# The MLP stage of a four-layer graph network: second weights centred on the chip, batch-statistics operations for the variances, and the residual sum moved to GpSimd

**Profile.** How to read it: one execution, slowest core, us unless ns; L and a number is a source line. 1 busy time by engine, 2 the same in 40 slices (tenths; PEclk the granted TensorE clock), 3 DMA queues, 4 the chain that set the end, 5 groups by cost and what they waited for, 6 DMA issues and landing times. The chain is left out here.

```text
span 6974.6 us, 101652 instructions
## 1 busy us (share of the span) xinstructions
PE 3372.9 (48%) x20244; PEld 2691.1 (39%) x20246; DVE 3693.6 (53%) x8446; ACT 2149.6 (31%) x5684; POOL 3628.9 (52%) x3958
## 2 busy tenths in 40 slices
PE   5476666754556555535677703332233352233322
PEld 3466556652445445424333303232232232232222
DVE  6566666666555556557777789432232322232333
ACT  2455555532555555533444408300000010000001
POOL 0555555532555555501566605166666636666664
PEclk8677887776666666657898855656655675665665
DMA  4454445543333333311211100211111121111111
GB/s 143 135 151 147 149 148 152 153 136 98 105 108 108 109 107 109 109 57 35 69 59 58 48 5 0 85 43 44 45 45 45 44 90 53 43 45 45 45 45 50
DMA packets 371343, 569.67 MB, mean 82 GB/s; under 512 B 87034, under 2 KB 247948, under 8 KB 370700
## 3 DMA queue, kind: packets, MB, share of 16 engines
q0 software_dynamic: 140272, 311.94, 15.6%
q1 hardware_dynamic: 230940, 256.45, 11.1%
HBM read 509.24 MB, written 58.86 MB: 81 GB/s over the span
## 5 line engine op out<-in xcount | busy, mean ns | idle before, releaser
L826 POOL DMA_INDIRECT ring<-kv_table,idx x1568 | 1503.4, 959 | 1075.7 <-DMA ring<-kv_table,idx 652.5
L2164 POOL DMA_INDIRECT rows_in<-rel_table,idx x1568 | 1485.7, 948 | 799.7 <-DMA rows_in<-rel_table,idx 408.3
L1343 PE MATMUL ps_s<-rows_in,onehot 128*128 x3520 | 720.7, 390 | 1629.8 <-SPq L2180 1390.2
L1343 PEld LDWEIGHTS ps_s<-rows_in,onehot 128*128 128x128 f32 x3520 | 674.7, 295 | 1675.9 <-issue 1674.6
L1370 DVE TENSOR_TENSOR acc<-acc,ps_s 128x128 f32 x880 | 250.0, 284 | 1454.6 <-PE ps_s L1343 1437.2
L959 PE MATMUL ps_s<-pv,lent 128*128 128x136 f32 x3520 | 826.5, 389 | 106.8 <-DVE acc L1018 106.3
L959 PEld LDWEIGHTS ps_s<-pv,lent 128*128 128x128 f32 x3520 | 711.4, 282 | 144.5 <-DVE acc L1018 132.9
L1352 DVE TENSOR_SCALAR onehot<-iota_row,dloc_e,ewn_e 128x128 f32<-128x128 f32 x1772 | 548.6, 358 | 196.8 <-issue 176.5
L1035 DVE TENSOR_TENSOR key<-ps_q,key 128x528 f32<-128x528 f32 x440 | 306.6, 706 | 644.3 <-ACT pv L915 367.6
L914 ACT COPY key<-ring 128x256 f32 x880 | 352.7, 401 | 753.9 <-PE ps_s L959 382.0
L1797 POOL DMA_INDIRECT from_src<-score_table,idx x432 | 424.3, 982 | 236.1 <-issue 111.2
(11 more groups left out here) (340 smaller groups left out, 4971.1 us busy)
## 6 DMA issues: line engine op xcount, KB each, us to landing
dl_row<-dloc_slots SPq DMA_DIRECT2D x132, 640.0 KB, 3.9
eb<-in_edge_attr SPq DMA_DIRECT2D x440, 128.0 KB
ring<-kv_table,idx POOLq DMA_INDIRECT x1568
rows_in<-rel_table,idx POOLq DMA_INDIRECT x1568, 2.5
flags<-flag_rows SPq DMA_DIRECT2D x88, 168.0 KB
rel_table<-y_out SPq DMA_DIRECT2D x14, 1024.0 KB, 4.3
lo_row<-lo_rows SPq DMA_DIRECT2D x44, 256.0 KB, 4.1
rel_table<-y_out SPq DMA_DIRECT2D x14, 768.0 KB, 3.6
```

Of the source, the lines that this page charges most:

```text
L826: pool.indirect_dma_start(ring3[:, s % (2 * RING), :], None, kv_table, bass.IndirectOffsetOnAxis(ap=idx[:, s:s + 1], axis=0))\
L1343: last_mm = pe.matmul(to, one(n, j), ring_rows(places[m], j), start=(j == 0), stop=(j == 1))
L2164: pool.indirect_dma_start(rows3[:, t, :], None, table, bass.IndirectOffsetOnAxis(ap=idx[:, t:t + 1], axis=0))\
```

**Old kernel.**

| what | us |
| --- | --- |
| median of 3 runs | 6979.37 (6979.01 to 6992.54) |
| the profiled execution, its own time | 6976.4 |
| its span in the trace | 6974.6 |
| MLP stage: first group's b2 sum (L1622) starts | 3122.33 |
| MLP stage: last VectorE operation ends | 3262.05 |

**Task.**

```python
h = jax.nn.silu(out @ W1 + b1)          # out: [N, 256], W1: [256, 256]
h = h @ W2 + b2                         # W2: [256, 128]
h = _layer_norm(h, ln_gamma, ln_beta)   # (h - mu) * rsqrt(var + 1e-5) * gamma + beta
return x + h
...
x = _layernorm(x + _L1_gnn_ref(...), axis=-1)
```

**Patch.** Four things change, all in this stage.

- The second weights and b2 are centred once, at the stage's start: from each row of W2 and from b2 the mean over the 128 outputs is taken away, by five small VectorE operations (`prepared`). h is then centred when it comes out of the product, and the first norm subtracts no mean.
- `norm_group` becomes `norm_factors`: per window a `bn_stats` and a `bn_aggr` (seven of each per norm) give mean and variance, ScalarE takes the root with eps as its bias, VectorE the reciprocal.
- The 896-wide products with the factor and with gamma become seven `scalar_tensor_tensor` of 128 columns; the second norm's subtraction and scaling become seven `tensor_scalar` of 128 columns.
- GpSimd makes `base` = 2x + beta in two operations and in two buffers in turn; VectorE's sum with x (L1630) goes. The wait of `base` for VectorE becomes `normed.at(g - 1)`, from the third group on. The loops of GpSimd and VectorE over the groups are written out.

```diff
+        def norm_factors(dve, link, y3, stats, mean_var, factor, measured, rooted, n):
+            for w in range(G):
+                last = dve.bn_stats(stats[:, w * 6:(w + 1) * 6], y3[:, w, :])
+            link(last)
+            for w in range(G):
+                last = dve.bn_aggr(mean_var[:, 2 * w:2 * w + 2], stats[:, w * 6:(w + 1) * 6])
+            link(last)
+            dve.sem_inc(measured.sem, 1)
+            dve.wait_ge(rooted.sem, rooted.at(n))
+            link(dve.reciprocal(factor[:, :], factor[:, :]))
...
-                base = sb(done, "base", [P, G * D])
+                base = sb(done, "base", [P, 2 * G * D])
...
-                        with pool.Fori(0, NG) as g:
-                            pool.wait_ge(turned.sem, turned.at(g * 2))
-                            pool.wait_ge(based.sem, based.at(g))
+                        def bases(g, k, first):
+
+                            if not first:
+                                pool.wait_ge(turned.sem, turned.at(g * 2))
+                                pool.wait_ge(based.sem, based.at(g))
                             pool.tensor_copy(xg[:, 0:GD], x[:, bass.ds(g * GD, GD)]).then_inc(got_x.sem, 1)
                             pool.wait_ge(got_x.sem, got_x.at(g + 1))
-                            pool.wait_ge(normed.sem, normed.at(g))
-                            pool.tensor_tensor(grouped(base), xg[:, 0:GD].rearrange("p (g c) -> p g c", g=G),
-                                               by_window(beta_b), ALU.add).then_inc(based.sem, 1)
+                            if g > 1:
+                                pool.wait_ge(normed.sem, normed.at(g - 1))
+                            pool.tensor_tensor(base2[:, k, :], xg[:, 0:GD], xg[:, 0:GD], ALU.add).then_inc(doubled.sem, 1)
+                            pool.wait_ge(doubled.sem, doubled.at(g + 1))
+                            both = base2[:, k, :].rearrange("p (g c) -> p g c", g=G)
+                            pool.tensor_tensor(both, both, by_window(beta_b), ALU.add).then_inc(based.sem, 1)
...
-                            act_e.wait_ge(needed.sem, needed.at(n))
-                            act_e.activation(squares[:, :], squares[:, :], ACT.Sqrt).then_inc(ready.sem, 1)
+                            act_e.wait_ge(measured.sem, measured.at(n))
+                            act_e.activation(factor[:, :], mean_var[:, 1::2], ACT.Sqrt, bias=eps[:, :]).then_inc(rooted.sem, 1)
...
+                        pe.wait_ge(prepared.sem, PREPARED)
...
+                            norm_factors(dve, link, y3, stats, mean_var, factor, measured, rooted, g * 2 + 1)
+                            for w in range(G):
+                                last = dve.scalar_tensor_tensor(y3[:, w, :], y3[:, w, :], factor[:, w:w + 1], gamma_b[:, :],
+                                                                ALU.mult, ALU.mult)
+                            link(last)
                             dve.wait_ge(based.sem, based.at(g + 1))
-                            dve.tensor_tensor(y[:, :], y[:, :], base[:, :], ALU.add).then_inc(normed.sem, 1)
+                            dve.tensor_tensor(y[:, :], y[:, :], base2[:, g % 2, :], ALU.add).then_inc(normed.sem, 1)
                             dve.wait_ge(normed.sem, normed.at(g + 1))
-                            link(dve.tensor_tensor(y[:, :], y[:, :], x[:, bass.ds(g * GD, GD)], ALU.add))
+                            norm_factors(dve, link, y3, stats, mean_var, factor, measured, rooted, g * 2 + 2)
+                            to = grouped_at(x, g)
+                            for w in range(G):
+                                last = dve.tensor_scalar(to[:, w, :], y3[:, w, :], mean_var[:, 2 * w:2 * w + 1], factor[:, w:w + 1],
+                                                         ALU.subtract, ALU.mult)
+                            link(last)
```

More of the change, by code:

```diff
@@ L1500, in mlp_layer @@
                 ht = sb(done, "ht", [P, 2 * G * D])
-                base = sb(done, "base", [P, G * D])
+                base = sb(done, "base", [P, 2 * G * D])
                 y = sb(done, "y", [P, G * D])
-                sq = sb(done, "sq", [P, G * D])
-                sums, squares = sb(done, "sums", [P, G]), sb(done, "squares", [P, G])
+                stats = sb(done, "stats", [P, 6 * G])
+                mean_var, factor = sb(done, "mean_var", [P, 2 * G]), sb(done, "factor", [P, G])
+                w2_mean, b2_mean, eps = sb(done, "w2_mean", [P, 2]), sb(done, "b2_mean", [P, 1]), sb(done, "eps", [P, 1])
                 ps_x = pb(done, "ps_x", [P, 1024])
@@ L1510, in mlp_layer @@
                                         "ml_made", "ml_added", "ml_chain", "ml_based", "ml_normed"))
-                needed, ready = signal("ln_needed"), signal("ln_ready")
+                prepared, doubled, measured, rooted = (signal("ml_" + n) for n in ("prepared", "doubled", "measured", "rooted"))
                 GD = G * D
                 HALF = GD // 2
-                LINKS = 16
+                PREPARED, LINKS = 5, 8
+                base2 = base[:, :].rearrange("p (k n) -> p k n", k=2)
                 by_window = lambda t: t[:, :].unsqueeze(1).to_broadcast([P, G, D])
@@ L1533, in _ @@
                         pool.wait_ge(loaded.sem, 16 * 8)
-                        with pool.Fori(0, NG) as g:
-                            pool.wait_ge(turned.sem, turned.at(g * 2))
-                            pool.wait_ge(based.sem, based.at(g))
+                        def bases(g, k, first):
+                            if not first:
+                                pool.wait_ge(turned.sem, turned.at(g * 2))
+                                pool.wait_ge(based.sem, based.at(g))
                             pool.tensor_copy(xg[:, 0:GD], x[:, bass.ds(g * GD, GD)]).then_inc(got_x.sem, 1)
                             pool.wait_ge(got_x.sem, got_x.at(g + 1))
-                            pool.wait_ge(normed.sem, normed.at(g))
-                            pool.tensor_tensor(grouped(base), xg[:, 0:GD].rearrange("p (g c) -> p g c", g=G),
-                                               by_window(beta_b), ALU.add).then_inc(based.sem, 1)
+                            if g > 1:
[4 more added lines that the diff above has]
+                            pool.tensor_tensor(both, both, by_window(beta_b), ALU.add).then_inc(based.sem, 1)
+                        for g in range(NG):
+                            bases(g, g % 2, g == 0)
                     @block.scalar
@@ L1618, in _ @@
                         dve.wait_ge(loaded.sem, 16 * 8)
-                        with dve.Fori(0, NG) as g:
+                        prep = chain(dve, prepared)
+                        prep(dve.memset(eps[:, :], EPS))
+                        w2_3 = w2[:, :].rearrange("p (k c) -> p k c", k=2)
+                        prep(dve.tensor_reduce(w2_mean[:, :], w2_3, AX.X, ALU.add))
+                        prep(dve.scalar_tensor_tensor(w2_3, w2_mean[:, :].unsqueeze(2).to_broadcast([P, 2, D]), -1.0 / D, w2_3,
+                                                      ALU.mult, ALU.add))
@@ L1620, in _ @@
+                        prep(dve.tensor_reduce(b2_mean[:, :], b2_b[:, :], AX.X, ALU.add))
+                        prep(dve.scalar_tensor_tensor(b2_b[:, :], b2_mean[:, :].to_broadcast([P, D]), -1.0 / D, b2_b[:, :],
+                                                      ALU.mult, ALU.add))
+                        assert prep.count[0] == PREPARED
+                        y3 = grouped(y)
+                        for g in range(NG):
                             link = chain(dve, chained, g * LINKS)
@@ L1621, in _ @@
                             dve.wait_ge(made.sem, made.at(g + 1))
-                            dve.tensor_tensor(grouped(y), ps_y[:, 0:GD].rearrange("p (g c) -> p g c", g=G),
+                            dve.tensor_tensor(y3, ps_y[:, 0:GD].rearrange("p (g c) -> p g c", g=G),
                                               by_window(b2_b), ALU.add).then_inc(added.sem, 1)
                             dve.wait_ge(added.sem, added.at(g + 1))
-                            norm_group(dve, link, grouped(y), grouped(sq), sums, squares, grouped(y), needed, ready, g * 2 + 1)
@@ L1626, in _ @@
-                            link(dve.tensor_tensor(grouped(y), grouped(y), by_window(gamma_b), ALU.mult))
+                            norm_factors(dve, link, y3, stats, mean_var, factor, measured, rooted, g * 2 + 1)
[3 more added lines that the diff above has]
+                            link(last)
@@ L1627, in _ @@
                             dve.wait_ge(based.sem, based.at(g + 1))
-                            dve.tensor_tensor(y[:, :], y[:, :], base[:, :], ALU.add).then_inc(normed.sem, 1)
+                            dve.tensor_tensor(y[:, :], y[:, :], base2[:, g % 2, :], ALU.add).then_inc(normed.sem, 1)
                             dve.wait_ge(normed.sem, normed.at(g + 1))
-                            link(dve.tensor_tensor(y[:, :], y[:, :], x[:, bass.ds(g * GD, GD)], ALU.add))
```

(8 more changed lines are left out.)

**After the run.** Run time went down by 0.7%.

The kernel after takes 6931.88 us, the median of four runs (6930.22 to 6945.31); beside it the kernel before took 6979.19 (6977.30 to 6992.54). The ratio is 0.993, with a 95% interval of 0.9917 to 0.9943: faster by about 47 us. The forecast was 6932, within 6920 to 6948.

The account below looks back on a forecast made before the run. A chain through VectorE, GpSimd and TensorE, 20.92 us a group, was taken to bound the stage. After: 5 x 13.6 + 12.9 + 12.3 = 93.2 us instead of 139.7, 46.5 less, so 6932 us for the whole, range 6920 to 6948.

Parts of the forecast that it names:

- The two buffers: GpSimd's `base` in this stage: needed almost two groups later, so that it leaves the chain.
- the chain: Path per group before: VectorE to its sum, GpSimd's `base` and copy, TensorE's turn and `ps_y`; 20.92 us, the whole period.
- The rival in which GpSimd stays in the chain: The stage, as if the second buffer gave no room: 19.8 us a group, 131 in all, whole 6970; chance 0.03.
- stretched ones in five groups: Sign in VectorE's closing operations: stretched in the first five groups, 1.88 us in the last two.
- The hold: VectorE's seven closing operations wait for GpSimd's second sum, from 10.35 until 11.7 us, so the group ends at 13.6.
- the round of ScalarE and TensorE: From hidden products to hidden products, through Silu, table loads, root, copies and turn: 12.9 us, deciding only the sixth period.
- the rival without a hold: VectorE's closing operations not held, so the round decides: stage 89.7 us, 50.0 less, whole 6928; chance 0.20.
- The price of the statistics: VectorE's `bn_stats` 0.23 us apart and `bn_aggr` 0.10, seven of each with gaps: 2.53 us a set.
- the lower bounds: Least spacing on VectorE: `bn_stats` 0.20 us as a plain pass over 128 columns, `bn_aggr` 0.09 as the smallest operation.
- The sum: The stage's seven groups: five periods of 13.6, one of 12.9, last group 12.3, together 93.2 us instead of 139.7.
- At no cost: Centring the weights, some 2 us at the stage's start, and GpSimd's sum with x are covered; centring uncovered costs 2 to 5.
- the rival with the lower one: TensorE at its lower clock (1.2 GHz) throughout the stage: 24.8 us a group, 161 in all, whole 7000; chance 0.02.

Follow-up runs that it names:

- e1: The kernel after with one buffer for `base` again, so each `base` waits for the group before; stage 116.0 us, whole 7001.04 us.
- e2: The kernel after with the old 896-wide norm passes and uncentred weights, keeping two buffers and GpSimd's second sum; stage 126.5 us, whole 7017.44 us.
- e5: The kernel after with ScalarE's loop over the groups written out; stage 86.64 us, whole 6974.89 us against 7028.13 for the kernel before.
- e3: The kernel after with the second sum with x back on VectorE and one sum on GpSimd, still two buffers; stage 89.85 us, whole 6987.36 us.
- e6: e5 with the hidden products ordered by halves, those on the turned x first; stage 88.47 us, whole 6962.84 us.

**Why the prediction was right, and where it was not.**

**The two buffers** did what the working says: GpSimd left the chain, and e1 puts it back. The rival in which GpSimd stays in the chain is out (131 us for the stage).

**What decides a period** was named wrongly. The step that failed is "I take them as held until 11.7, so that the group ends at 11.7 + 1.91 = 13.6 us". The hold exists (e2, e5), but in this kernel it costs 0.06 us in the first group, whose closing operations take 1.94, and nothing after that: they take 1.88 or 1.89 in all the others, where the prediction named stretched ones in five groups as its sign. First, GpSimd's sums end at 3149.69, 10.9 us into the group and not 11.7: VectorE's sum with `base` ends earlier, and x + x took 1.68 us instead of 2.07. Second, the closing operations don't stand ready at 10.35. The working gave each root with its reciprocal 0.57 us, as before; but ScalarE makes the second root behind the four Silu and a table load, and VectorE waited 1.69 us for it. Both come at 10.9. So the round of ScalarE and TensorE decides from the second group on, forecast at 12.9 and measured at 12.81 to 12.90: this is the rival without a hold (89.7 us for the stage, measured 88.4), by another reason than that rival gave. The first period, 12.54, is e5's held one: its closing operations end 1.62 us behind GpSimd's sum. e5 divides the two: take a load out of the round, and the hold is there at once.

**The price of the statistics** was too high. The groups by line after, shapes apart (busy us, mean ns of one, idle before):

```profile
L1458 DVE BATCH_NORM_STATS2 stats<-y 128x6 f32<-128x128 f32 x98 | 20.3, 279 | 0.5
L1461 DVE BATCH_NORM_AGGREGATE mean_var<-stats 128x2 f32<-128x6 f32 x98 | 8.1, 153 | 0.5
...
L1648 DVE SCALAR_TENSOR_TENSOR y<-y,factor,gamma_b 128x128 f32<-128x128 f32 x49 | 13.5, 347 | 0.2
...
L1657 DVE TENSOR_SCALAR x<-y,mean_var,factor 128x128 f32<-128x128 f32 x49 | 13.2, 342 | 0.3
```

Seven `bn_stats` take 1.45 us, so they start (1.45 - 0.279) / 6 = 0.195 us apart; seven `bn_aggr` take 0.58, so 0.071 apart. I had 0.23 and 0.10, and even the lower bounds were 0.20 and 0.09. That `bn_stats` would cost less than a plain pass had been excluded; one takes 0.279 where the plain pass took 0.284. For `bn_aggr` the nearest rows were too far off. A set with its gaps is 2.1 us instead of 2.53, which is why the last group is 11.54 and not 12.3; each root with its reciprocal cost 0.1 more than the 0.57 of before, where nothing delayed it. The products and the closing operations, priced from the last layer norm, were right (1.93 and 1.88 for 1.91). The Trainium skill, VectorE: DVE Perf Modes, section on the TRN2 errata, gives 58 cycles and one per column; an estimate by it is 0.194 and 0.067 us, which agrees with the spacing of both new operations, but not with the time of one alone (0.279 and 0.153), nor with the spacing of the two that take a scalar from a column (about 0.26).

**The sum.** Instead of 5 x 13.6 + 12.9 + 12.3 = 93.2 the stage is 12.54 + 12.84 + 12.90 + 12.89 + 12.90 + 12.81 + 11.54 = 88.4. The term that was mis-sized is the five periods of 13.6, by 0.7 to 1.1 us each, 3.9 in all; the last two terms, 12.81 for 12.9 and 11.54 for 12.3, make the other 0.9.

**At no cost** held. In the timeline of the stage's start the weights are centred beside GpSimd's first copy and sum. The last step, a pass over 128 columns, took 1.33 us beside that sum, and was done before the first group's hidden products begin:

```profile
3106.01 0.93 POOL L1540 COPY xg<-x 128x896 f32<-128x896 f32 x1 [125.34 <-DMA beta_b<-in_L_gnn_ln_beta]
...
3106.55 0.66 DVE L1633 SCALAR_TENSOR_TENSOR w<-w_mean,w 128x256 f32<-128x256 f32 x1
3107.02 1.73 POOL L1544 TENSOR_TENSOR base<-xg 128x896 f32<-128x896 f32 x1
3107.57 1.33 DVE L1636 SCALAR_TENSOR_TENSOR b_b<-b_mean,b_b 128x128 f32<-128x128 f32 x1
...
3112.70 9.34 PE L1602 MATMUL ps_h<-xt,w 128*128 128x448 f32 x16 [1.08 <-ACT xt L1564]
```

From the first copy to the first sum with b2 are 20.25 us, where 20.01 stood; the later start is that of the copy itself (3102.32 before), which waits for the stage's constants to land. The second x on GpSimd is covered too, but it is worth little: e3 puts it at 1.4 us. TensorE was granted its higher clock in all six periods (1.00), so the rival with the lower one is out; the lower one shows only at the stage's start, where the first turn took 1.73 us as before, and in the last group, where TensorE has no work.

**What to carry to other kernels.**

When a chain is cut, write down the next two or three bounds with the order in which each engine gives out its results: a root that stands behind other work on ScalarE comes when that engine gets to it, not one root's time after it is asked for. Bounds that lie within a microsecond of the next must be shortened together: here they were the round (12.9), VectorE held by GpSimd (12.55), TensorE's order (12.24) and VectorE alone (11.54). e5's edit alone brought 1.8 us of the stage and e6's on top of it nothing, until the third buffer moved GpSimd's sum beside operations that it didn't hold; all three brought 7.4. Where a forecast hits, compare it stage by stage, since unchanged parts can move by as much as the error.

**What was not expected of the hardware.**

- A `bn_aggr` over six numbers starts 0.071 us after the one before, where the smallest operations before had led to an estimate of 0.09 at least.
- GpSimd's sum of a tile with itself takes 1.68 us for 896 columns, and that with `beta_b`, repeated over the windows, 2.07. Whether the one tile or the plain layout makes the difference was not tested.
- Seven short `tensor_scalar` on VectorE are held by a running GpSimd sum as one wide pass is: they wait for about the whole rest of it (overlap less 0.25 us). `bn_stats` and `bn_aggr` beside the same sums were not (1.45 and 0.58 us throughout).
- With ScalarE's groups in a loop of the program, the first copy and the first root each got a table load of 1.28 us in every turn (3149.47 and 3140.77); with the loop written out, the same copy follows the root with none (3197.38).
